# The last slot of three mixtures of experts in a new order, and the layer norm that closes the first

## The edit

In the last slot of every mixture TensorE does the first up half, then the products down of the slot ahead, then the second up half, and then this slot's own products down. ScalarE and VectorE follow the same order: first half, result of the slot ahead, second half. In the closing rows of the first mixture the centring of each row tile, which needs only its mean, is put between the short operations that make the inverse root of the variance.

```diff
@@ -1665,7 +1665,8 @@
         load_begun = st.sem("load_begun")
         BACK = [(0, 3), (3, 6), (6, 9), (9, NT)]
         reloaded = [st.sem(f"reloaded{b}") for b in range(len(BACK))]
-        params_in, offset_added, joined = (st.sem(x) for x in ("params_in", "offset_added", "joined"))
+        params_in, offset_added, joined, centred, closed = (st.sem(x) for x in (
+            "params_in", "offset_added", "joined", "centred", "closed"))
         written = st.sem("written")
         SCORES = [(0, 6), (6, NT)]
         block = st.block()
@@ -1821,12 +1822,14 @@
                     ins = pe.transpose(prow[:, c * P:(c + 1) * P], rows[r][:, c * P:(c + 1) * P], g.ident[:, :])
                 ins.then_inc(rows_turned, 1)
 
-            def go_up(t):
+            def go_up(t, halves):
                 j, s, u, _, _ = t
-                pe.wait_ge(rows_t_ready, j + 1)
-                pe.wait_ge(up_act, j + 2)
-                pe.wait_ge(up_dve, j + 2)
-                for b, (m0, m1) in enumerate(HALVES):
+                if 0 in halves:
+                    pe.wait_ge(rows_t_ready, j + 1)
+                    pe.wait_ge(up_act, j + 2)
+                    pe.wait_ge(up_dve, j + 2)
+                for b in halves:
+                    m0, m1 = HALVES[b]
                     pe.wait_ge(h_taken[b], j)
                     for k in range(1 + gated):
                         for m in range(m0, m1):
@@ -1835,7 +1838,8 @@
                                 ins = pe.matmul(pup[b][k][:, (m - m0) * P:(m - m0 + 1) * P], up[u][:, w:w + P],
                                                 rows_t[u][:, c, :], start=(c == 0), stop=(c == DC - 1))
                     ins.then_inc(hidden_ready[b], 1)
-                pe.sem_inc(up_used[u], 1)
+                if 1 in halves:
+                    pe.sem_inc(up_used[u], 1)
 
             def go_down(t):
                 j, s, u, _, _ = t
@@ -1852,12 +1856,17 @@
             def body(t, prev):
                 if prev is None:
                     turn_rows(t)
-                go_up(t)
+                if is_last(t):
+
+                    go_up(t, (0,))
+                    go_down(prev)
+                    go_up(t, (1,))
+                    return
+                go_up(t, (0, 1))
                 if prev is None:
                     per_slot(pshare[:, 0:2 * W], lambda m, ki: share_col[0:m, :, ki, :], shares_found,
                              [(shares_spread, 1), (shares_spread, 1)])
-                if not is_last(t):
-                    turn_rows(after(t))
+                turn_rows(after(t))
                 if prev is not None:
                     go_down(prev)
 
@@ -1942,16 +1951,21 @@
                     e, own_side = expert_of(act, following(t))
                     copy_up(act, act.copy, UP_CUT, UW, up_act, following(t), e, own_side)
                 hidden_out(t, 0)
+                if is_last(t):
+                    hidden_high(t, 0)
+                    if gated:
+                        result_out(prev)
+                        hidden_out(t, 1)
+                    hidden_high(t, 1)
+                    return
                 if gated:
                     hidden_out(t, 1)
-                if not is_last(t):
-                    rows_out(following(t))
+                rows_out(following(t))
                 for b in range(2):
                     hidden_high(t, b)
                 if gated and prev is not None:
                     result_out(prev)
-                if not is_last(t):
-                    copy_down(following(t), e, own_side)
+                copy_down(following(t), e, own_side)
 
             last = tiles(act, S, body)
             if gated:
@@ -2160,6 +2174,13 @@
                     e, own_side = expert_of(dve, following(t))
                     copy_up(dve, dve.tensor_copy, 0, UP_CUT, up_dve, following(t), e, own_side)
                 hidden_out(t, 0)
+                if is_last(t):
+                    hidden_low(t, 0)
+                    if biased:
+                        result_out(prev)
+                    hidden_out(t, 1)
+                    hidden_low(t, 1)
+                    return
                 hidden_out(t, 1)
                 hidden_low(t, 0)
                 hidden_low(t, 1)
@@ -2192,14 +2212,35 @@
                     done[0] += 1
                     dve.bn_aggr(mv[:, i, :], g.stats[:, i, :]).then_inc(step, 1)
                 dve.wait_ge(step, done[0])
-                inverse_root()
+                v, half_, sq = root[:, 0, :], root[:, 1, :], root[:, 2, :]
+                dve.tensor_scalar(v, mv[:, :, 1], EPS, None, ALU.add).then_inc(root_asked, 1)
+
+                def centre(tiles_):
+                    for i in tiles_:
+                        dve.scalar_tensor_tensor(xn[:, i, :], xn[:, i, :], mv[:, i, 0:1], gain[:, :],
+                                                 ALU.subtract, ALU.mult).then_inc(centred, 1)
+
+
+                centre(range(0, 3))
+                dve.wait_ge(root_ready, 2)
+                dve.reciprocal(half_, half_).then_inc(closed, 1)
+                centre((3,))
+                dve.wait_ge(closed, 1)
+                dve.tensor_tensor(sq, half_, half_, ALU.mult).then_inc(closed, 1)
+                centre((4,))
+                dve.wait_ge(closed, 2)
+                dve.tensor_tensor(sq, sq, v, ALU.mult).then_inc(closed, 1)
+                centre((5,))
+                dve.wait_ge(closed, 3)
+                dve.tensor_scalar(sq, sq, -0.5, 1.5, ALU.mult, ALU.add).then_inc(closed, 1)
+                centre((6,))
+                dve.wait_ge(closed, 4)
+                dve.tensor_tensor(rstd[:, :], half_, sq, ALU.mult).then_inc(closed, 1)
+                centre(range(7, NT))
+                dve.wait_ge(closed, 5)
                 dve.wait_ge(offset_added, 1)
                 for i in range(NT):
-                    done[0] += 1
-                    dve.scalar_tensor_tensor(xn[:, i, :], xn[:, i, :], mv[:, i, 0:1], gain[:, :], ALU.subtract, ALU.mult) \
-                       .then_inc(step, 1)
-                for i in range(NT):
-                    dve.wait_ge(step, done[0] - NT + i + 1)
+                    dve.wait_ge(centred, i + 1)
                     dve.scalar_tensor_tensor(g.x[:, i, :], xn[:, i, :], rstd[:, i:i + 1], g.x[:, i, :],
                                              ALU.mult, ALU.add).then_inc(joined, 1)
                 dve.wait_ge(joined, NT)
```

## The program it belongs to

```python
# first mixture
sparse = (one_hot(topk_idx, E) * topk_vals[..., None]).sum(axis=-2)
h = relu(einsum('bsd,edh->ebsh', x, W1) + b1[:, None, None, :])
ex = einsum('ebsh,ehd->ebsd', h, W2) + b2[:, None, None, :]
out = einsum('bse,ebsd->bsd', sparse, ex) + x
mu = out.mean(axis=-1, keepdims=True)
var = ((out - mu) ** 2).mean(axis=-1, keepdims=True)
out = (out - mu) * rsqrt(var + 1e-5) * gamma + beta
# second and third mixture, per expert
h = silu(xt @ W1[e]) * (xt @ W3[e])
out = out + h @ W2[e] * comb[:, e:e + 1]
# around each of them
x = x + layer(layernorm(x))
```

## Where the time went without the edit

| | |
|---|---|
| time, median of 3 (lowest to highest) | 1975.85 us (1975.39 to 1978.23) |
| profiled execution: its own time, its span | 1976.66 us, 1974.9 us |
| busy: TensorE, VectorE, ScalarE, GpSimd | 89%, 70%, 57%, 26% |
| mean granted clock of TensorE | 0.939 |
| last slot of the first mixture: up matmuls start, last-but-one scatter starts | 597.80 us, 605.55 us |
| last slot of the second mixture: last-but-one scatter starts | 1514.35 us |
| VectorE adds the offset to the whole of x (first mixture) | 609.11 us, for 3.08 us |
| SiLU, product, cast, subtract of four 128s of the hidden width | 0.60, 0.69, 0.62, 0.73 us |
| SiLU, product of two 128s | 0.38, 0.42 us |
| result scaled by the share | 0.47 us |
| one product down (128 x 256), start to start | 0.12 us |
| centring one row tile in the closing rows (4.44 us for 11) | 0.40 us |

### Profiler output for the unedited kernel

The page is one execution under the profiler, slowest core; times in us unless marked ns, Lnnn a source line. Parts: engine busy times, 40 slices in busy tenths (PEclk is TensorE's granted clock), DMA queues, the critical chain, the costliest instruction groups (busy, mean ns, idle before and its releaser), DMA issues. The chain is left out here.

```text
span 1974.9 us, 38903 instructions
## 1 busy us (share of the span) xinstructions
PE 1764.4 (89%) x13078; PEld 1655.4 (84%) x13078; DVE 1391.1 (70%) x2716; ACT 1132.8 (57%) x1963; POOL 515.1 (26%) x341
## 2 busy tenths in 40 slices
PE   7899698999993849799999988999997879899997
PEld 4697598999992736699999988999997568899997
DVE  5565665788886575899999996555654569656564
ACT  2333333788982314676767764666663378466664
POOL 0110310444551000223333301444441000045551
PEclk9899897999996969899999997999999889799999
DMA  1230223577522310100000005453312112434432
GB/s 57 74 106 1 74 88 112 172 219 259 181 37 73 107 62 0 52 30 16 30 15 29 15 12 197 132 174 90 90 24 43 51 60 73 160 83 131 128 82 47
DMA packets 54523, 167.26 MB, mean 85 GB/s; under 512 B 7296, under 2 KB 34304, under 8 KB 46944
## 3 DMA queue, kind: packets, MB, share of 16 engines
q1 hardware_dynamic: 30416, 134.94, 19.4%
q0 software_dynamic: 18240, 24.92, 7.3%
q10 hardware_dynamic: 5776, 6.24, 0.9%
HBM read 144.18 MB, written 23.28 MB: 85 GB/s over the span
## 5 line engine op out<-in xcount | busy, mean ns | idle before, releaser
L1835 PE MATMUL mix_pup<-mix_rows_t,mix_up 128*128 128x128 f32 x4432 | 512.5, 276 | 2.8 <-ACT mix_rows_t L1897 2.8
L1835 PEld LDWEIGHTS mix_pup<-mix_rows_t,mix_up 128*128 128x128 f32 x4432 | 504.8, 193 | 4.2 <-ACT mix_rows_t L1897 4.2
L2149 DVE TENSOR_TENSOR mix_down<-mix_w_down,mix_down 128x2048 fp32r<-128x2048 f32 (+1 forms) x95 | 202.3, 2130 | 161.6 <-ACT mix_down L1932 160.4
L2210 POOL DMA_INDIRECT mix_rows<-slot_rows,mix_ids x95 | 204.6, 2154 | 382.5 <-DVE mix_ids L2076 261.8
L2219 POOL DMA_INDIRECT slot_out<-mix_y,mix_ids x95 | 162.4, 1709 | 398.2 <-ACT mix_y L1906 272.6
L77 PE MATMUL mix_pout<-mix_down,mix_h_t 128*128 128x256 f32 x702 | 206.4, 294 | 2.7 <-ACT mix_y L1906 1.6
L79 PE MATMUL mix_pout<-mix_down,mix_h_t 128*128 128x256 f32 x702 | 198.6, 283 | 0.0
L78 PE MATMUL mix_pout<-mix_down,mix_h_t 128*128 128x256 f32 x702 | 198.5, 283 | 0.0
L1177 ACT CAST heads_att_t<-heads_turned 128x512 fp32r<-128x512 f32 (+1 forms) x352 | 131.8, 462 | 108.1 <-PE heads_turned L1120 108.1
L1752 ACT COPY mix_up<-mix_w_up 128x1800 f32 (+2 forms) x95 | 160.4, 1689 | 29.5 <-issue 28.7
L1932 ACT CAST mix_down<-mix_w_down 128x2048 fp32r (+1 forms) x95 | 167.5, 1763 | 11.5 <-PE mix_pout L79 10.9
(11 more groups left out here) (354 smaller groups left out, 3775.5 us busy)
## 6 DMA issues: line engine op xcount, KB each, us to landing
mix_w_down<-in_w_down SPq DMA_DIRECT2D x24, 1024.0 KB, 5.2
mix_w_up<-in_w_up SPq DMA_DIRECT2D x16, 1028.0 KB, 5.1
mix_w_up<-in_w_up SPq DMA_DIRECT2D x8, 2048.0 KB, 8.2
att_adj<-in_adj_rows SPq DMA_DIRECT2D x22, 704.0 KB, 4.1
mix_w_up<-in_w_up SPq DMA_DIRECT2D x8, 1536.0 KB, 6.8
spread_adj<-in_adj_t SPq DMA_DIRECT2D x11, 704.0 KB, 4.1
heads_mask<-in_adj_rows SPq DMA_DIRECT2D x11, 704.0 KB, 4.1
gat_adj<-in_adj_t SPq DMA_DIRECT2D x11, 704.0 KB, 4.0
```

Of the source, the lines that this page charges most:

```text
L1835: ins = pe.matmul(pup[b][k][:, (m - m0) * P:(m - m0 + 1) * P], up[u][:, w:w + P], rows_t[u][:, c, :], start=(c == 0), stop=(c == DC - 1))
L2149: dve.tensor_tensor(low[:, :].unsqueeze(1), weights.down[:, bass.ds(own_side, 1), 0:KH * D], high[:, :].bitcast(F32).unsqueeze(1), ALU.sub ...
L2210: pool.indirect_dma_start(out=rows[j % 4][:, :], out_offset=None, in_=tok[:, :], in_offset=bass.IndirectOffsetOnAxis(ap=ids[:, j:j + 1], a ...
```

## On the chip

The kernel needs nearly the same time, 0.2% less.

| | before | changed |
|---|---|---|
| median of 20 runs (lowest to highest) | 1975.91 us (1973.08 to 1980.5) | 1973.6 us (1969.14 to 1975.12) |
| profiled execution, span | 1974.9 us | 1972.1 us |
| mean granted clock of TensorE, profiled execution | 0.939 | 0.94 |

The ratio is 0.998, 95% interval 0.9973 to 0.9987: the kernel became faster, by 2.6 to 5.3 us. The ratio compares the means of the 20 runs, 1976.80 and 1972.86 us, which lie 3.9 us apart; the medians lie 2.3 us apart. Single runs of one kernel spread over 6.0 to 7.4 us, more than the effect, so what follows compares stretches inside the traces, each measured from an event just ahead of it.

What follows compares the result with a forecast made beforehand. Each mixture's end was taken to be bound by its last two chained scatters, until the last result is late. Terms 1.6 - 0.15 - 0.2 + 0.4, about 1.6 us (0.08%), gave 1974.3 us, range 1972.6 to 1976.8.

Steps and rivals of the forecast that it cites:

- the term for the closing rows: First mixture's closing rows: 1.54 us from the root's first operation to the first centring shrink to some 1.1 us, 0.4 won.
- Third mixture: Third mixture's last slot: scatter ahead starts 1.76 us earlier, last scatter at 1962.3 to 1962.5 against 1964.07, 1.6 us won.
- Second mixture: Second mixture's last slot: scatter ahead moves by 3.5 us, but the chain behind the second half ends last, 0.15 us lost.
- First mixture's last slot: Last result starts at about 608.95 instead of 608.71; last scatter probably follows the offset add behind it, 0.2 us lost.
- The way to slower: Last result ends last in all three mixtures, 1 us each, nothing won: 1978 us; slower by over 0.2% had chance 0.04.
- Everything else unchanged: Rest of the program, outside the mixtures' last slots and the first mixture's closing rows: unchanged.

## Afterwards

### Why the prediction was wrong in size

The time fell, as forecast, but by more: 3.9 us between the means and 2.3 us between the medians of 20 runs, a ratio of 0.998 (0.9973 to 0.9987), where 1.6 us (0.08%) were forecast. The step that failed is the term for the closing rows: 0.4 us forecast, 1.09 us measured. The time forecast was 1974.3 us and the median 1973.6. That it came so near says little, since stretches that the change does not touch vary by up to 3 us from trace to trace.

**The main cause** is two local savings, 1.65 us at the end of the third mixture and 1.09 us in the first mixture's closing rows. Below, the stretches are counted from the scatter of the last slot but two (slot 34 in the first mixture, 26 in the others); "the scatter ahead" is that of the last slot but one. They are measured in six traces: the kernel before, the changed kernel, and four kernels with a part of the change or a variant of one, all with VectorE's offset add in its old place.

| stretch | old order | new order | forecast | measured |
|---|---|---|---|---|
| first mixture, scatter of slot 34 to reload | 16.56 to 16.83 us (4 traces) | 16.61, 16.73 us | 0.2 lost | 0, within the spread |
| closing rows, root's first operation to the sum | 5.90 us (3 traces) | 4.81 us (2) | 0.4 won | 1.09 won |
| second mixture, scatter of slot 26 to reload | 17.90 to 18.18 us (4) | 18.13, 18.23 us | 0.15 lost | 0.1 lost, within the spread |
| third mixture, scatter of slot 26 to the copy out | 15.67 to 15.78 us (3) | 14.00 to 14.11 us (3) | 1.6 won | 1.65 won |

Together 2.6 us, which lies at the lower edge of the measured interval (2.6 to 5.3 us). These savings are shown in the traces; no whole time of a kernel with only one of them is clear of its own noise.

**Third mixture: right.** The step was that moving the last slot's second up half behind the products down starts the scatter ahead 1.76 us earlier, that the last scatter then starts as it lands, and that the last result is ready about then. The scatter ahead came 5.73 us after that of slot 26 instead of 7.51, and the last scatter moved from 12.04 to 10.32 us after it. It now waits for its result, which ends some 0.2 us behind the landing, as much as the forecast allowed. With only this mixture reordered it was 10.31, so this one carries all that the slots bring in the traces.

**Second mixture: right.** The step was that the chain behind the moved half (32 matmuls there) ends later than the landing that was waited for. The result of the last slot started 14.50 us after that of slot 26 instead of 13.91, and GpSimd waited for it instead of a DMA. An earlier scatter ahead, by 3.6 us, became idle time of GpSimd.

**First mixture's last slot: the cause right, the loss not there.** The step was that the last scatter hangs on VectorE's offset add behind the last result, and that this result comes 0.24 us later. The first half of this is shown: in six traces the scatter ends 1.42 to 1.43 us after the add ends, whether it starts 10.4 or 10.9 to 11.0 us after the scatter of slot 34, and with the add put behind the last landing it took 1.55 us instead of 3.5 to 4.15. It is no matter of being the last scatter: in the kernel before, eight scatters inside the loop that started during another such VectorE instruction took 1.99 to 3.70 us, and ended 1.46 to 1.47 us after it. The rule in the Trainium skill, page "SBUF — State Buffer", section "Who interferes with whom", is that a VectorE instruction with two SBUF inputs contends with a GpSimd instruction that reads SBUF; by that rule the traces agree, as the add has two such inputs and the scatter takes its row numbers from an SBUF tile. The second half was mis-sized: the last result started 9.63 to 9.64 us after the scatter of slot 34, against 9.59 to 9.62 in the old order. So the new order earned nothing and cost nothing. With the add put behind the last landing, the reload followed the scatter of slot 34 by 14.22 us in the new order and 14.71 in the old, so there the new order is worth some 0.5 us, by one trace of each.

**Closing rows: the term that failed.** The step was that 1.54 us between the root's first operation and the first centring shrink to 1.1 us of short operations between the centrings, 0.4 us won. The 1.1 us is what the six short operations come to by their own durations, 0.17 to 0.23 us each. Measured, the next instruction starts 0.08 us after a short operation when it doesn't depend on it, so the six together cost 0.45 us (4.81, less the 4.36 us that eleven centrings take from start to start) instead of 1.54. With all centrings ahead of the chain, which hides only ScalarE's round trip, 5.51 us passed; with the interleaving 4.81. The difference of 0.70 us is what the forecast left out. The Trainium skill, page "VectorE: DVE Perf Modes", section "The DRAIN you can't avoid", says that a VectorE operation is followed by a flush of its pipeline, and that a next operation which is not held starts earlier; the traces agree with the second of these, as a centring starts 0.08 us after the start of a short operation of 0.17 us.

**The way to slower: the wait came, the cost did not.** The fear was that the last result, and not the scatter ahead, ends last in all three mixtures, at 1 us each. In the changed kernel's trace the last scatter did wait for its result in all three, but at a cost of 0, 0.1 and some 0.2 us. The sum given for it was off, too: 3 us on top of 1975.9 is 1978.9 us, and not 1978.

**Everything else unchanged: right for the instructions, but not quiet.** The changed kernel's trace was 1.3 us ahead at the first mixture's weight load (319.60 against 320.90 us), where nothing differs. In eight kernels that are all the same up to there the load was issued at 318.15 to 320.94 us, and with the closing rows alone changed at 320.94: this is a spread from run to run and no effect of the change. Nor is it the only one: from the end of the first mixture's closing rows to the scatter of slot 26 in the second, 873.7 to 876.7 us passed in the same eight, and from the second's reload to the scatter of slot 26 in the third 427.1 to 429.8 us. Single runs of the changed kernel at a mean granted clock of 0.943 or 0.944 took 1969.1 to 1972.7 us, those at 0.938 to 0.940 took 1974.0 to 1975.1 us, so the spread goes with the granted clock. Whether the centre of the measured gain, 0.2% or 3.9 us, holds more than the 2.6 us that the traces show is open: the closing rows alone gave a ratio of 0.9996 and the slots alone 0.9994, together 0.1%, each with an interval of 0.09% either way.

### What to carry to other kernels

Where the end of a stage is a chain of transfers that wait for one another, moving work to start the earlier transfer sooner pays only up to the point where the last result is ready: here 1.65 us where the moved half was 16 matmuls, and nothing where it was 32. Price a short instruction between longer, independent ones by the distance between starts in a trace, not by its duration; put dependent short chains between independent work. And look at what VectorE does when GpSimd starts the last scatter: an add with time to spare lengthened the end of a stage by 2.0 us in the old order and 2.5 us in the new, in the traces.

### What the runs showed of the hardware that was not expected

An f32 tensor_tensor of 128 x 2816 on VectorE, both inputs in SBUF, which ran when an indirect scatter started on GpSimd, held that scatter until 1.43 us after its own end, in six traces out of six, so that it took 3.48 to 4.15 us instead of 1.55. Subtracts of 128 x 2048 and 128 x 512 with both inputs in SBUF did the same to eight scatters inside the loop of the kernel before, each of which ended 1.46 to 1.47 us after the subtract. The same add put under the reload, a transfer issued from the queues of the sync engine and ScalarE, did no harm that shows: the reload's data reached VectorE 4.24 to 4.33 us after its issue, with the add beside it, and 4.25 to 4.32 us without.

VectorE operations of 0.16 to 0.17 us on 128 x 11 elements cost 0.08 us from start to start before an instruction that doesn't depend on them, and 0.20 to 0.21 us before one that does.
